# Attention scores written to HBM in four row quarters, with the last transfers and the routing plan reordered, in a one-core language-model tower

## The chip, the cores and the metric

The kernel runs on one core of a Trainium2 chip. The metric is device time in microseconds, from launch to end. The engines are named as in the profile: PE (TensorE matrix products), DVE (VectorE), ACT (ScalarE), POOL (GpSimd) and SP (SyncE, which here only waits and issues DMA transfers).

## The reference

32 sequences of 128 tokens, width 192, go through three layers:

```python
h = token_layer(x, mask, graph)        # embed, mix by graph, dense, LayerNorm
h = h + attention(layernorm(h))        # 12 heads of 64, a band of 65 neighbours
h = h + experts(layernorm(h))          # 8 experts, each token goes to its best 2

# attention: for each offset di in -32 .. 32
d = einsum('bhnd,bhnd->bhn', Q, roll(K, -di, axis=2))
band[..., di] = where((pos + di >= 0) & (pos + di < N), d, 0)
scores = pad(band, 63 zeros)           # 65 band values, then 63 zeros
out = softmax(scores) @ V              # column j of the band meets row j of V
```

Query row n therefore needs only the products with key columns n-32 to n+32, and they have to be turned from a diagonal into 65 straight columns. The router takes the two largest logits of eight; the two experts' outputs are mixed by the softmax of the two.

## The kernel before

The program has two stages on the same core, each written out by hand for every engine: nothing but the order of the code decides what an engine does next, and semaphores join the engines.

**Attention stage.** A step s handles one sequence (a pair p = s // 2 shares the projections). For sequence n: PE makes all 128 x 128 products of each head (`scores`, L1198), ACT copies them into `score` (L621), SP writes them to an HBM scratch, `shear` (`write_scores`, L273), and reads them back with a row pitch one element longer, which turns diagonals into columns (`read_band`, L280), into `prob`. A slot of `shear` has 32 zero pad columns and 128 score columns. Then DVE takes the band's maximum (`maximum`, L886), POOL subtracts it (`subtract_max`, L461), ACT takes the exponential (`exps`, L629), DVE normalises (`normalise`, L894), ACT fills the 63 equal columns (`fill`, L637), PE turns the probabilities (`turn_prob`, L1213), weighs V (`weigh`, L1222) and makes the output rows (`output`, L1239). DVE adds the residual and takes the statistics (`residual2`, L909), POOL makes 1/sigma (`rstd2_`, L472), DVE normalises (`norm2`, L924); PE turns the rows and makes the router's logits (`turn_x2` L1249, `router` L1257), and DVE copies them (`take_logits`, L934).

Sequences are routed in six batches (`BATCHES`): `choose` (DVE, L938) finds the two experts of each token, `rank` (PE, L1264) counts the tokens ahead, `place` (DVE, L970) makes each token's slot, and `scatter(n)` (POOL, L478) writes the 2 x 128 entries of sequence n into `slots` with two indirect DMAs. Batch 3 is sequences 22 to 25, batch 4 is 26 to 29, batch 5 is 30 and 31.

Two steps run between others in the loop: one expert's up-projection weights are split into a rounded part and a remainder (`load_raw` SP L301, `high_raw` ACT L672, `low_raw` POOL L466, `store_split` SP L310), and finished rows are stored (`store_h2` L290, `store_x2` L295).

A loop writes steps 0 to 29. The last two sequences, 30 and 31, are written out by hand behind it on each engine: SP L395-413, POOL L568-580, ACT L767-806, DVE L1075-1103, PE L1365-1402. Behind that DVE works out the plan, 20 small dependent operations (L1105-1136): how many tiles of 128 tokens each expert has (`tiles`), their running sum (`upto`, in three doubling steps), the row in `slots` of each of 71 tiles (`row_of`) and its expert (`expert_of`).

**Expert stage.** SP waits for the plan and for all 64 scatters (`fetched`, L1475), and loads each tile's token list; POOL gathers the tokens' rows, PE runs the up projection, the turn and the down projection of tile after tile, and POOL adds the results to the output.

The lines on SP around sequences 30 and 31, where the diff starts:

```python
            write_scores(B - 2)
            store_h2(NP - 3)
            load_raw(RAW_AT[B - 2])
            store_x2(NP - 3)
            write_scores(B - 1)
            read_band(B - 2)
            read_band(B - 1)
```

## Time and profile before

| what | us |
|---|---|
| three runs | 899.75, 901.29, 901.68 (median 901.29) |
| the profiled execution, its own time | 899.94 |
| its span, first to last instruction | 897.9 |
| PE busy in the span | 796.5 (89%) |
| DVE, ACT, POOL busy | 561.3, 436.5, 479.6 |
| attention stage, up to the last scatter's issue | 0 to 557 |
| expert stage | 560 to 898 |

Some 2 us lie around the span. A row of the timeline gives the start, the duration, the engine, the line, the operation with out<-in, how many are merged into it (x2), and in brackets the idle time before it and what ended that. SPq rows are SP's DMA issues: their duration is that of the issue, not of the transfer. In the critical chain, work is followed back from the last instruction.

### The profile page before, as it was taken

Reading aid. Unit: us, or ns where it says so; the run is one execution under the profiler, and the core shown is the slowest. Engines: PE = TensorE matmul, PEld = TensorE weight load, DVE = VectorE, ACT = ScalarE, POOL = GpSimd, SP = SyncE. Lnnn points to the kernel's source line nnn. Section 1 sums busy time; section 2 is a strip of 40 time slices with the busy share of each in tenths; the row PEclk is TensorE's granted clock in tenths of the full one; section 3 lists DMA queues with packets and bytes.
Section 4 is the critical chain, followed back from the end, with each engine's and each line's share of the span. In section 5 each row is a group of like instructions: output and inputs, shape, how many; then the busy total and the mean of one; then the engine's idle time right before and its main releaser. Section 6 shows DMA issues by size and latency. Waiting matters only on the chain.

```text
span 897.9 us, 19640 instructions
## 1 busy us (share of the span) xinstructions
PE 796.5 (89%) x6264; PEld 737.0 (82%) x6264; DVE 561.3 (63%) x1435; ACT 436.5 (49%) x873; POOL 479.6 (53%) x466
## 2 busy tenths in 40 slices
PE   1387999999999999999999851699999999999995
PEld 1376999999898999988898751598999999999994
DVE  3644777766886778766864576655555555555553
ACT  3124555565565555555555543344444444444441
POOL 4455443554357556665635356446656665665543
PEclk9988999999999999999999985699999999999998
DMA  8114546554565657466547785679432333333210
GB/s 202 44 51 138 143 130 162 151 144 117 148 169 122 162 121 171 139 136 117 139 104 165 143 199 142 185 176 244 62 56 51 53 52 53 54 56 53 37 16 0
DMA packets 167097, 103.40 MB, mean 115 GB/s; under 512 B 76650, under 2 KB 154668, under 8 KB 167002
## 3 DMA queue, kind: packets, MB, share of 16 engines
q1 hardware_dynamic: 148874, 81.89, 37.0%
q0 software_dynamic: 17216, 17.92, 11.2%
q10 hardware_dynamic: 912, 2.36, 1.0%
q8 instruction: 56, 0.92, 0.5%
q14 instruction: 39, 0.32, 0.2%
HBM read 52.45 MB, written 51.28 MB: 116 GB/s over the span
## 4 chain that ended last, share of the span: by engine, by line
PE 68%; DVE 11%; DMA 7%; POOL 6%; issue 6%; ACT 1%; SPq 1%; POOLq 0%; DVEq 0%; ACTq 0%
PE ps_h L1653 13%; PE ps_y L1676 13%; PE ps_r L1185 9%; PE ps_o L1242 5%; PE ps_hT L1665 5%; PE ps_r L1193 5%; PE ps_s L1209 4%; PE ps_o L1234 4%; PE ps_r L1219 3%; POOL slots L484 2%; DMA prob<-shear 2%; PE ps_m L1164 2%; PE ps_m L1156 2%; DMA w_dense<-in_dense_b 1%; DMA ffn_x<-x_rows,ffn_pair 1%
## 5 line engine op out<-in xcount | busy, mean ns | idle before, releaser
L1522 POOL DMA_INDIRECT out_rows<-ffn_yw,ffn_pair x71 | 112.0, 1578 | 117.3 <-DMA out_rows<-ffn_yw,ffn_pair 66.4
L1653 PE MATMUL ps_h<-w_in_all,ffn_xT 128*128 (+1 forms) x710 | 144.4, 349 | 0.5 <-issue 0.5
L1653 PEld LDWEIGHTS ps_h<-w_in_all,ffn_xT 128*128 128x128 f32 (+1 forms) x710 | 114.7, 191 | 17.9 <-issue 0.9
L1596 DVE TENSOR_TENSOR ffn_y_part<-ps_y,ffn_out_b 128x192 f32<-128x192 f32 x71 | 25.4, 357 | 132.1 <-PE ps_y L1676 132.1
L1560 ACT ACTIVATE ffn_hT_hi<-ps_hT 128x512 fp32r<-128x512 f32 (+1 forms) x142 | 61.9, 488 | 84.4 <-PE ps_hT L1665 84.4
L464 POOL TENSOR_TENSOR prob<-prob,band_max 128x780 f32<-128x780 f32 x32 | 48.9, 1530 | 91.3 <-DVE band_max L892 91.2
L1552 ACT ACTIVATE ffn_h<-ps_h 128x768 f32<-128x768 f32 x71 | 57.7, 812 | 80.3 <-PE ps_h L1653 79.1
L1676 PE MATMUL ps_y<-w_out,ffn_hT_hi 128*128 x426 | 93.0, 354 | 0.7 <-ACT ffn_hT_hi L1560 0.7
L1510 POOL DMA_INDIRECT ffn_x<-x_rows,ffn_pair x71 | 77.4, 1090 | 27.1 <-issue 20.7
L585 ACT ACTIVATE score<-ps_s 128x1024 f32<-128x1024 f32 x64 | 51.9, 812 | 81.1 <-PE ps_s L1209 81.1
L484 POOL DMA_INDIRECT slots<-entry,pos x64 | 65.7, 1027 | 18.6 <-issue 18.1
L1193 PE MATMUL ps_r<-w_v,xT 128*128 128x384 f32 (+1 forms) x320 | 73.9, 361 | 1.0 <-DVE probT L810 0.9
L1589 DVE TENSOR_TENSOR ffn_hT_lo<-ps_hT,ffn_hT_hi 128x512 fp32r<-128x512 f32 (+1 forms) x142 | 72.6, 553 | 3.2 <-ACT ffn_hT_hi L1560 1.1
L1185 PE MATMUL ps_r<-xT,w_q 128*128 128x256 f32 (+1 forms) x480 | 72.4, 299 | 2.0 <-DVE xT L871 2.0
L1676 PEld LDWEIGHTS ps_y<-w_out,ffn_hT_hi 128*128 128x128 f32 x426 | 72.1, 189 | 1.0 <-issue 0.9
L1242 PE MATMUL ps_o<-w_o,oT 128*128 128x192 f32 x384 | 69.1, 330 | 2.7 <-ACT oT L585 2.7
L1185 PE MATMUL ps_r<-xT,w_k 128*128 128x256 f32 (+1 forms) x480 | 68.6, 291 | 1.2 <-ACT v L585 1.2
L1219 PE MATMUL ps_r<-ident,prob 128*128 128x128 f32 x384 | 59.5, 282 | 9.6 <-DVE prob L907 6.4
L1185 PEld LDWEIGHTS ps_r<-xT,w_q 128*128 128x128 f32 (+1 forms) x480 | 63.3, 198 | 4.7 <-issue 4.7
L1242 PEld LDWEIGHTS ps_o<-w_o,oT 128*128 128x128 f32 x384 | 61.7, 190 | 3.3 <-ACT oT L585 3.3
L1185 PEld LDWEIGHTS ps_r<-xT,w_k 128*128 128x128 f32 (+1 forms) x480 | 62.3, 194 | 2.0 <-ACT v L585 1.5
L1676 PE MATMUL ps_y<-w_out,ffn_hT_lo 128*128 x426 | 60.2, 277 | 0.0
(179 smaller groups left out, 1664.8 us busy)
## 6 DMA issues: line engine op xcount, KB each, us to landing
shear<-score SPq DMA_DIRECT2D x32, 768.0 KB, 5.1
prob<-shear SPq DMA_DIRECT2D x32, 390.0 KB, 4.2
w_in_all<-w_up SPq DMA_DIRECT2D x8, 1152.0 KB
w_out<-in_wout SPq DMA_DIRECT2D x8, 576.0 KB, 11.8
up_raw<-in_wi SPq DMA_DIRECT2D x8, 384.0 KB
w_up<-up_hi SPq DMA_DIRECT2D x8, 384.0 KB
w_up<-up_raw SPq DMA_DIRECT2D x8, 384.0 KB
w_up<-up_hi SPq DMA_DIRECT2D x16, 192.0 KB
```

Of the source, the lines that this page charges most:

```text
L484: pool.indirect_dma_start(slots, bass.IndirectOffsetOnAxis(ap=pos[:, c, n:n + 1], axis=0), entry[:, c, n, :], None).then_inc(scattered, 16)
L1185: mm = pe.matmul(bank[:, h * 2 * S:(h + 1) * 2 * S], w_split[m][0:n, cw, c0:c0 + P], xT[p % 3][0:n, cx, :], start=i == 0, stop=i == len(TE ...
L1193: mm = pe.matmul(bank[:, 0:A // 2], xT[p % 3][0:k, cx, j * S:(j + 1) * S], w_v[0:k, cw, half * (A // 2):(half + 1) * (A // 2)], start=i == ...
L1219: mm = pe.transpose(bank[:, (h % 4) * S:(h % 4 + 1) * S], prob[:, t % 3, h], ident[:])
L1242: mm = pe.matmul(ps_attn, oT[:, c, :], w_o[:, c, :], start=c == 0, stop=c == AC - 1)
L1510: pool.indirect_dma_start(x[k][:], None, x2_rows, bass.IndirectOffsetOnAxis(ap=token(t), axis=0), bounds_check=T - 1, oob_is_err=False).th ...
L1522: pool.indirect_dma_start(out, bass.IndirectOffsetOnAxis(ap=token(t), axis=0), yw[t % 3][:], None, bounds_check=T - 1, oob_is_err=False, c ...
L1552: act.activation(h[t % 2][:], ps_h[t % 2][:, 0:F], ACT.Gelu).then_inc(gelu_done, 1)
L1560: act.activation(hT_hi[:, c0:c1, :], ps_hT[:, c0 * P:c1 * P].rearrange("p (c s) -> p c s", s=P), ACT.Copy).then_inc(hT_high, 1)
L1589: dve.tensor_tensor(hT_lo[:, c0:c1, :], ps_hT[:, c0 * P:c1 * P].rearrange("p (c s) -> p c s", s=P), hT_hi[:, c0:c1, :].bitcast(f32), ALU.s ...
L1653: mm = pe.matmul(ps_h[t % 2][:, c0:c1], xT[k][0:n, cx, :], w_in[0:n, bass.ds(e, 1), cw, c0:c1].rearrange("p o f -> p (o f)"), start=i == 0 ...
L1676: mm = pe.matmul(ps_y[:, 0:n], hT[:, c, :], w_out[:, bass.ds(e, 1), c, 0:n].rearrange("p o n -> p (o n)"), start=c == 0 and hT is hT_hi, s ...
```

## The change

- `write_scores` issues four DMAs of 32 query rows in place of one of 128. Each carries only the columns that a band of its rows can reach: 64, 96, 96 and 64 of 128. The waits on `shear_out` count four transfers.
- SP, at sequences 30 and 31: the score writes and both band reads come first; the stores of pair 13, the weight split and the load of the first up-projection weights come later.
- POOL: two more scatters stand ahead of the last `rstd2_`, and `low_raw` stands two steps later. ACT: `high_raw` stands behind the last `exps`.
- DVE: `place` of batch 3 stands in one piece ahead of `residual2` of sequence 28, `take_logits(13)` stands ahead of `maximum(30)`, and `place` of batch 4 ahead of `residual2(31)`. PE: `rank` of batch 4 stands ahead of `output(31)`.
- The plan: the running sum takes two operations (a product with a triangular mask, a sum) in place of seven, the rows are made ahead of the experts, and SP waits for the first 12 of 16 steps only.

```diff
+WRITES = P // HALF
-PLAN_OPS = 20
+ROW_OPS, PLAN_OPS = 12, 16
...
@@ write_scores, read_band (SP)
-                sp.dma_start(shear[s % 2, 0:P * PITCH].rearrange("(n h m) -> n h m", h=NH, m=SLOT)[:, :, HALF:SLOT],
-                             score[:, s % 2]).then_inc(shear_out[s % 2], 16)
+                rows = shear[s % 2, 0:P * PITCH].rearrange("(n h m) -> n h m", h=NH, m=SLOT)
+                for r in range(0, P, HALF):
+                    c0, c1 = max(r - HALF, 0), min(r + 2 * HALF, S)
+                    sp.dma_start(rows[r:r + HALF, :, HALF + c0:HALF + c1], score[r:r + HALF, s % 2, :, c0:c1]
+                                 ).then_inc(shear_out[s % 2], 16)
...
-                sp.wait_ge(shear_out[s % 2], 16 * (s // 2 + 1))
+                sp.wait_ge(shear_out[s % 2], WRITES * 16 * (s // 2 + 1))
@@ behind the loop (SP)
             write_scores(B - 2)
-            store_h2(NP - 3)
-            load_raw(RAW_AT[B - 2])
-            store_x2(NP - 3)
             write_scores(B - 1)
             read_band(B - 2)
             read_band(B - 1)
-            store_split(RAW_AT[B - 2])
+            store_h2(NP - 3)
+            store_x2(NP - 3)
+            load_raw(RAW_AT[B - 2])
             load_out(0)
-            load_up(0)
             load_out(1)
             store_h2(NP - 2)
             store_x2(NP - 2)
+            store_split(RAW_AT[B - 2])
             load_out(2)
             load_out(3)
+            load_up(0)
@@ behind the loop (POOL)
-            for n in range(20, 22):
+            for n in range(20, 23):
                 scatter(n)
             subtract_max(B - 2)
-            low_raw(RAW_AT[B - 2])
+            scatter(23)
             rstd2_(NP - 2)
             subtract_max(B - 1)
-            for n in range(22, 25):
+            low_raw(RAW_AT[B - 2])
+            for n in range(24, 26):
                 scatter(n)
             rstd2_(NP - 1)
-            for n in range(25, B):
+            for n in range(26, B):
                 scatter(n)
@@ the plan (DVE)
-            step_of(dve.tensor_copy(upto[0][:], tiles[:]))
-            for i in range(3):
-                d = 1 << i
-                step_of(dve.tensor_copy(upto[i + 1][:, 0:d], upto[i][:, 0:d]))
-                step_of(dve.tensor_tensor(upto[i + 1][:, d:NE], upto[i][:, d:NE], upto[i][:, 0:NE - d], ALU.add))
+            step_of(dve.tensor_tensor(spread[:], upper[:], tiles[:].unsqueeze(1).broadcast_to([P, NE, NE]), ALU.mult))
+            step_of(dve.tensor_reduce(upto[:], spread[:], AX.X, ALU.add))
...
@@ sync_part of the expert stage
-            sp.wait_ge(planned, PLAN_OPS)
+            sp.wait_ge(planned, ROW_OPS)
```

The orders of the engines, at three places. DVE from the maximum of sequence 30's band (`band_max`, L888) to the first sum of its normalisation (`band_sum`, L897); `pick` to `entry` are `place` of batch 3, `logits` is `take_logits(13)`. Before:

```order
L888 TENSOR_REDUCE band_max<-prob 128x12
L892 TENSOR_SCALAR band_max_0<-band_max 128x12
L989 TENSOR_TENSOR pick<-where,is 128x32
...
L996 TENSOR_TENSOR entry<-entry,e_gap 128x4
L810 COPY logits<-ps_m 128x16
L917 TENSOR_TENSOR h<-ps_o,h_res 128x192
L919 BN_STATS stats<-h 128x6
L923 BN_AGGR mv<-stats 128x2
L897 TENSOR_REDUCE band_sum<-prob 128x12
```

and now:

```order
L817 COPY probT<-ps_r 128x512
L817 COPY logits<-ps_m 128x16
L895 TENSOR_REDUCE band_max<-prob 128x12
L899 TENSOR_SCALAR band_max_0<-band_max 128x12
L924 TENSOR_TENSOR h<-ps_o,h_res 128x192
L926 BN_STATS stats<-h 128x6
L930 BN_AGGR mv<-stats 128x2
L904 TENSOR_REDUCE band_sum<-prob 128x12
```

The seven operations from `pick` to `entry` have gone from between the two, and the copy of the logits now stands ahead of the maximum.

PE from the turn of sequence 31's probabilities (`prob`) to the turn of its normalised rows (`x`); `is_any` is `rank` of batch 4, `w_o,oT` is `output(31)`. Before:

```order
L1219 MATMUL ps_r<-ident,prob 128x128 x12
L1234 MATMUL ps_o<-probT,v 64x128 x12
L1242 MATMUL ps_o<-w_o,oT 128x192 x6
L1270 MATMUL ps_m<-is_any,before 128x40
...
L1254 MATMUL ps_m<-ident,x 96x128 x4
```

and now:

```order
L1225 MATMUL ps_r<-ident,prob 128x128 x12
L1240 MATMUL ps_o<-probT,v 64x128 x12
L1276 MATMUL ps_m<-is_any,before 128x40
...
L1248 MATMUL ps_o<-w_o,oT 128x192 x6
L1260 MATMUL ps_m<-ident,x 96x128 x4
```

The output rows of sequence 31 now stand behind the ranking of batch 4.

POOL from the subtraction for sequence 31 (`prob`) to the last scatter; `ve` and `rstd` are `rstd2_(15)`, `up_raw` is `low_raw`. Before:

```order
L464 TENSOR_TENSOR prob<-prob,band_max_1 128x12x65
L484 DMA slots<-entry,pos 33920x2 x6
L474 TENSOR_SCALAR ve<-mv 128x2
L476 TENSOR_TENSOR rstd<-ve,minus_half 128x2
L484 DMA slots<-entry,pos 33920x2 x14
```

and now:

```order
L470 TENSOR_TENSOR prob<-prob,band_max_1 128x12x65
L475 TENSOR_TENSOR up_raw<-up_raw,up_hi 65x768
L490 DMA slots<-entry,pos 33920x2 x4
L480 TENSOR_SCALAR ve<-mv 128x2
L482 TENSOR_TENSOR rstd<-ve,minus_half 128x2
L490 DMA slots<-entry,pos 33920x2 x12
```

Twelve scatter DMAs stand behind the last `rstd`, where fourteen stood.

## Rows read from the trace of the kernel before

**Rows 1.** Busy time by stretch: us and (instructions) of each engine, clock, DMA share, GB/s.
```profile
100.00:150.00 50.00, 50.00 (x442) 46.44 (x442) 35.61 (x81) 28.84 (x55) 26.25 (x26) 1.00 0.56 151
540.00:560.00 20.00, 2.69 (x14) 2.09 (x12) 11.08 (x45) 8.71 (x9) 14.07 (x13) 0.50 0.60 148
```
**Rows 2.** Waits by engine and line: total us, times, longest.
```profile
DVE band_max L888 <- DMA prob<-shear: 18.8, 8, 4.4
```
**Rows 3.** Timeline of PE, DVE and ACT around the maximum of sequence 30.
```profile
513.04 1.06 PE L1261 MATMUL ps_m<-w_router,x2T 96*128 96x8 f32 x8
514.38 0.96 DVE L888 TENSOR_REDUCE band_max<-prob 128x12 f32<-128x780 f32 x1 [3.84 <-DMA prob<-shear]
517.94 0.19 ACT L635 ACTIVATE e_zero<-band_max 128x12 f32<-128x12 f32 x1
519.95 0.93 DVE L897 TENSOR_REDUCE band_sum<-prob 128x12 f32<-128x780 f32 x1
```
**Rows 4.** Timeline of DVE and PE behind two late bands, in the loop.
```profile
424.50 0.97 DVE L888 TENSOR_REDUCE band_max<-prob 128x12 f32<-128x780 f32 x1 [4.38 <-DMA prob<-shear]
426.33 0.96 PE L1219 MATMUL ps_r<-ident,prob 128*128 128x128 f32 x4 [2.17 <-DVE qk_odd L810]
483.58 0.97 DVE L888 TENSOR_REDUCE band_max<-prob 128x12 f32<-128x780 f32 x1 [3.27 <-DMA prob<-shear]
485.40 0.66 PE L1219 MATMUL ps_r<-ident,prob 128*128 128x128 f32 x4 [1.06 <-DVE qk_odd L810]
```
**Rows 5.** Timeline of POOL: the last rstd2_, the first and the last of 14 scatters.
```profile
537.40 0.22 POOL L474 TENSOR_SCALAR ve<-mv 128x2 f32<-128x2 f32 x1 [4.64 <-DVE mv L923]
538.62 1.06 POOL L484 DMA_INDIRECT slots<-entry,pos  x1 [0.19 <-DVE entry L995]
556.78 0.95 POOL L484 DMA_INDIRECT slots<-entry,pos  x1 [0.30 <-issue]
```
**Rows 6.** Timeline of DVE: first of the plan's seven sums, its rows, the wait behind.
```profile
548.82 0.31 DVE L1120 COPY upto<-tiles 128x8 f32<-128x8 f32 x1
...
554.18 0.20 DVE L1133 TENSOR_SCALAR row_of<-row_f 128x71 int32<-128x71 f32 x1
559.75 1.92 DVE L1574 MEMSET ffn_x<- 128x256 f32 x7 [4.84 <-DMA slots<-entry,pos]
```
**Rows 7.** Timeline of SP's DMA issues, odd step 29.
```profile
483.94 0.55 SPq L277 DMA_DIRECT2D shear<-score  x1
488.36 0.36 SPq L286 DMA_DIRECT2D prob<-shear  x1
```
**Rows 8.** Busy time by stretch: pad writes (128 B packets), score write (512 B packets).
```profile
21.00:22.00 1.00, 1.00 (x5) 1.00 (x4) 0.00 (x0) 0.97 (x2) 0.00 (x0) 1.00 0.93 115
486.00:487.00 1.00, 1.00 (x9) 1.00 (x9) 0.00 (x0) 0.63 (x1) 1.00 (x2) 1.00 1.04 292
```
**Rows 9.** Timeline of SP's DMA issues, even step 18.
```profile
319.91 0.52 SPq L277 DMA_DIRECT2D shear<-score  x1
320.47 0.94 SPq L306 DMA_DIRECT2D up_raw<-in_wi  x1
...
326.30 0.36 SPq L286 DMA_DIRECT2D prob<-shear  x1
```
**Rows 10.** Timeline of SP: the write of sequence 31, the reads of 30 and 31.
```profile
502.69 0.52 SPq L277 DMA_DIRECT2D shear<-score  x1
503.38 7.94 SPq L286 DMA_DIRECT2D prob<-shear  x2
```
**Rows 11.** Timeline of ACT, PE and DVE at high_raw, output(30) and output(31).
```profile
505.69 0.83 ACT L585 ACTIVATE up_hi<-up_raw 65x768 fp32r<-65x768 f32 x1
526.74 0.87 ACT L585 ACTIVATE oT<-ps_o 128x512 f32<-128x512 f32 x2
534.03 2.22 PE L1242 MATMUL ps_o<-w_o,oT 128*128 128x192 f32 x12 [0.53 <-ACT oT L585]
534.70 0.19 DVE L966 TENSOR_TENSOR is_any<-is 128x32 bf16<-128x32 f32 x1
```

More of the change, by code:

```diff
@@ L166, in attention_part @@
         tiles = sb("tiles", [P, NE])
-        upto = [sb(f"upto{k}", [P, NE]) for k in range(4)]
+        upto = sb("upto", [P, NE])
+        upper = sb("upper", [P, NE, NE])
+        spread = sb("spread", [P, NE, NE])
         jump = sb("jump", [P, NE])
@@ L623, in scores @@
                 if u == 0 and n >= 2:
-                    act.wait_ge(shear_out[n % 2], 16 * (n // 2))
+                    act.wait_ge(shear_out[n % 2], WRITES * 16 * (n // 2))
                 act.wait_ge(score_mm, 2 * n + u + 1)
@@ L778, in scalar_part @@
             o_t(B - 4, 1)
-            high_raw(RAW_AT[B - 2])
             turned(B - 3, 0)
@@ L790, in scalar_part @@
             exps(B - 1)
+            high_raw(RAW_AT[B - 2])
             o_t(B - 2, 0)
@@ L1074, in vector_part, with step_of, per_expert @@
                         choose(CHOOSE_AT[s])
+            planned = [0]
+            def step_of(ins):
+                planned[0] += 1
+                ins.then_inc(plan, 1)
+                dve.wait_ge(plan, planned[0])
+            def per_expert(t_):
+                return t_[:].unsqueeze(1).broadcast_to([P, TILES, NE])
+            step_of(dve.tensor_tensor(upper[:], expert_no[:].unsqueeze(2).broadcast_to([P, NE, NE]),
+                                      expert_no[:].unsqueeze(1).broadcast_to([P, NE, NE]), ALU.is_ge))
             maximum(B - 3)
@@ L1079, in vector_part @@
             values(B - 2, 0)
-            place(IN_STEPS - 1, True, False)
+            place(IN_STEPS - 1, True, True)
             residual2(B - 4)
@@ L1083, in vector_part @@
             turned(B - 3, 1)
+            take_logits(NP - 3)
             maximum(B - 2)
-            place(IN_STEPS - 1, False, True)
-            take_logits(NP - 3)
             residual2(B - 3)
@@ L1096, in vector_part @@
             choose(IN_STEPS)
+            place(IN_STEPS, True, True)
             residual2(B - 1)
-            place(IN_STEPS, True, True)
             norm2(NP - 1)
@@ L1103, in vector_part @@
             place(IN_STEPS + 1, True, True)
-            planned = [0]
-            def step_of(ins):
-                planned[0] += 1
-                ins.then_inc(plan, 1)
-                dve.wait_ge(plan, planned[0])
-            def per_expert(t_):
-                return t_[:].unsqueeze(1).broadcast_to([P, TILES, NE])
             dve.wait_ge(rank_free, len(BATCHES))
@@ L1119, in vector_part @@
             step_of(dve.tensor_reduce(tiles[:], over[:], AX.X, ALU.add))
[L1120 to L1124 removed]
+            step_of(dve.tensor_tensor(spread[:], upper[:], tiles[:].unsqueeze(1).broadcast_to([P, NE, NE]), ALU.mult))
+            step_of(dve.tensor_reduce(upto[:], spread[:], AX.X, ALU.add))
             step_of(dve.tensor_scalar(jump[:], tiles[:], float(-P), float(REGION), ALU.mult, ALU.add))
             step_of(dve.tensor_tensor(passed[:], tile_no[:].unsqueeze(2).broadcast_to([P, TILES, NE]),
[L1127 to L1129 removed]
+                                      per_expert(upto), ALU.is_ge))
             step_of(dve.tensor_tensor(jumps[:], passed[:], per_expert(jump), ALU.mult))
@@ L1133, in vector_part @@
             step_of(dve.tensor_scalar(row_of[:], row_f[:], float(NOWHERE), None, ALU.min))
+            assert planned[0] == ROW_OPS, planned[0]
+            step_of(dve.tensor_reduce(owner[:], passed[:], AX.X, ALU.add))
+            step_of(dve.tensor_scalar(expert_of[:], owner[:], float(NE - 1), None, ALU.min))
             step_of(dve.tensor_tensor(changed[:], owner[:, 1:TILES], owner[:, 0:TILES - 1], ALU.is_gt))
@@ L1397, in tensor_part @@
                 weigh(B - 1, u)
+            rank(IN_STEPS, NP - 2)
             output(B - 1)
-            rank(IN_STEPS, NP - 2)
             turn_x2(NP - 1, NP, IN_STEPS + 1)
```

3 lines of the change are left out of this document (removed).

## The prediction

> **What bounds the kernel now.** I first read the busy time by stretches. In the middle of the attention loop PE is busy for the whole stretch at full clock [rows 1]: there only work taken off PE counts, and the change takes none. From 540 to 560 us, ahead of the expert stage, PE is busy for 2.7 of 20 us [rows 1]. So the change can earn in two places: in the loop where a late band makes PE wait, and between the last scores and the first expert tile; the expert stage itself is not touched and shifts as a whole.
>
> For the loop I read the waits. DVE waited 18.8 us, 8 times, for a band to come back from HBM [rows 2]; 3.84 of these belong to sequence 30 [rows 3], so some 15.0 us in 7 waits are the loop's. The timeline tells what such a wait costs PE: 4.38 us on DVE became 2.17 on PE, and 3.27 became 1.06 [rows 4]: 3.23 of 7.65, or 0.42 us of PE for one of DVE.
>
> For the tail I read the critical chain and then the timelines. The chain goes from the late band of sequence 30 through its softmax and the last two sequences' outputs to POOL's scatters: 14 are issued in a row from 538.62 to 556.78 behind the last 1/sigma [rows 5], and the expert stage starts when the last of them has landed, at 559.75 [rows 6]. The plan's rows were ready at 554.38 [rows 6].
>
> **The change, part by part.** *The write in quarters, odd step.* Now the write is issued at 483.94 and its landing lets the read go at 488.36: 4.42 us [rows 7]. The 786 kB take 2.69 us at 292 GB/s [rows 8], so 1.73 us are issue and landing. Packets of 512 B took 16 x 512 x 1.04 / 292 = 29.2 ns of an engine, those of 128 B 16 x 128 x 0.93 / 115 = 16.6 ns [rows 8]. On a line between the two, 256 B cost 20.8 and 384 B 25.0. Each of 16 DMA engines has 24 packets of each quarter: 24 x (20.8 + 25.0 + 25.0 + 20.8) = 2.20 us in place of 96 x 29.2 = 2.80, so 0.6 us saved. The page on DMA of the Trainium skill ("DMA: Bandwidth & Descriptors", Specifications) speaks against the short packets: below 512 B an engine does a read-modify-write and misses line rate. The trace agrees that they miss the rate (115 GB/s against 292), not that they take longer each; by the rule at its worst the 0.6 us would be zero.
>
> The issue is new four times. A quarter's issue lies between 0.36 us (the read, as many packets as a whole write) [rows 7] and 0.94, what the issue right behind a score write took [rows 9]; I take 0.45, since the whole took 0.55 [rows 7]. The last quarter then starts 3 x 0.5 = 1.5 us late and ends at 1.5 + 1.73 + 0.50 = 3.7; the packets allow 1.73 + 2.20 = 3.9. So the read goes after 3.9 instead of 4.4: 0.5 earlier. With 0.94 it would be 3 x 0.99 + 1.73 + 0.50 = 5.2, 0.8 later; if packets cost by their bytes alone, 1.0 earlier.
>
> *Even step.* Up to four more issues stand between write and read on SP; in step 18 the read goes 6.39 us after the write, and the first of the four alone takes 0.94 [rows 9]. Four of 0.94 behind four of 0.5 make 5.8: still below this step's 6.4, but above the 4.4 of a write alone. I take zero here.
>
> *In the loop together:* 7 late bands, each 0 to 0.5 us earlier; with 0.35 on average that is 2.4 us on DVE and, by 0.42, **1.0 us** on PE. Ends: all 15.0 us gone, -6.3; all 15 even bands 1 us later, 15 x 0.42 = +6.3. Where bands are in time, PE's own work hides the edit; without that cover each band would cost its full lateness.
>
> *The band of sequence 30.* Its read went at 503.38, just behind the write of 31 at 502.69 [rows 10], and the band was there at 514.38 [rows 3]: 11.0 us, sharing the queue with that write, the stores and a weight load. Now the write of 31 starts no later than 502.69, and its four issues end by 504.7, where the read goes. It loses the stores ahead of it and 38% of the write. Its own 96 packets an engine need 2.0 us by the 260 B packet's place on the line, and with 1.73 for issue and landing the earliest end is 508.4; the same 11.0 us again would be 515.7. Stores and weights gone, I expect it well below the middle. Yet **DVE cannot use it then**: the copy of pair 13's logits now stands ahead of the maximum, and PE's router product for it ends at 514.10 [rows 3]. So the maximum starts at about 514.3 as before: a wait on PE takes the place of the wait on DMA. Gain here: 0.
>
> *`place` out of the way.* The exponential's last piece ended at 518.13, yet the normalisation began at 519.95 [rows 3], since batch 3's `place` stood between. It now runs ahead of the residual of sequence 28, where DVE waits for PE anyway. Gain: **1.8 us**.
>
> *`high_raw` moved.* It takes 0.83 us of ACT [rows 11] and now stands right ahead of the copies of oT for sequence 30, which began directly behind the exponential [rows 11]; output(30), the router and the turn of 31 follow in line. Loss: **0.8 us**.
>
> *`rank` ahead of output(31).* Output(31) began at 534.03, while `is_any`, for which the ranking waits, was done at 534.89 [rows 11]. On the same scale `is_any` comes 0.8 later, at 535.7; with an allowance of 0.4 us for the ranking's five short products, output(31) starts at 536.1, 2.1 later than before (the 0.8 included). Against the 1.8 gained, residual, 1/sigma and the first of the last scatters come **0.3 us later**. The earlier `place` of batch 4 buys nothing, since the scatters wait behind 1/sigma anyway.
>
> *Two scatters less in the last row.* Fourteen took 13 intervals in 18.16 us, 1.40 each [rows 5]. Two less: **-2.8 us**. The two go into POOL's 4.64 us of idle time ahead of the last 1/sigma [rows 5], beside `low_raw`; without that idle time they would cost their 2.8 again. Entries of sequences 30 and 31 must be placed by the ninth of the twelve, 8 x 1.40 = 11.2 us after the first; before, the plan that follows them was in its fourth step at 548.82 [rows 6], 10.2 us after the first scatter, so they were placed in time and should be again.
>
> *The plan.* Seven sums of at most 0.31 us each [rows 6], 2.2 in all at most, become two, and two expert steps move behind the rows. Rows come earlier and gain nothing: they were ready 5.4 us ahead of the scatters' landing [rows 6], and with the scatters 2.5 sooner they would be 2.9 ahead even if nothing were shortened. Without that cover what the plan saves would count. The mask is one more operation of at most 0.31 us, ahead of DVE's waits. The stores, the split and the loads of weights that SP issues later are first wanted when the scatters have landed, some 557; the last of them in line, the first expert's up weights (1.35 MB, an estimate of 4.6 us at 292 GB/s), now stand behind the split, which follows the softmax of 31 by some 3 us, near 530.
>
> **Sum:** tail +0.3 - 2.8 = -2.5, loop -1.0: -3.5 us. Against the profiled execution's own 899.94 that is 896.4; it lies 1.35 below the median of the runs shown, 901.29, so for the median I say **897.8**. The tail's ends: -0.7 if the band of 30 is late again and takes the 1.8, -4.6 if the two moves of 2.1 cost nothing. About 0.2%, 1.8 us, is what a measurement of this kernel tells from no change.
>
> **Rivals.** *The quarters hold the bands up (slower).* SP must issue three DMAs more before each read. Each even band 1 us later than DVE needs it gives +6.3, less 2.5: +3.8, 905.1. It decides from 0.4 us of lateness on average (2.5 / 6.3). For it: the 0.94 us issues behind a score write [rows 9]. Against: a quarter has a quarter of the packets. "DMA: Bandwidth & Descriptors" (Rules for kernel authors) of the Trainium skill stands with this rival: transfers of disjoint partition parts serialize, one 128-partition transfer is better. No run so far shows a split one.
>
> *The tail gives its gain back (no change).* The band of sequence 30 lands after 514.3, or the last landings take longer: -0.7 and little in the loop, 900.4. For it: bands took 11 us here.
>
> *The loop's late bands mostly go.* -5 and -2.5: 893.8. For it: less traffic ahead of every read. Against: slow reads also met scatters, which stay.
>
> *The early band counts in full.* Landing at 508 instead of 514.38 gives 5.9 more than forecast: 891.9. The order of DVE and the router's end [rows 3] speak against it.
>
> **How the numbers follow.** Forecast 43% (895.5 to 899.4), late bands go 20%, early band in full 5%, tail gives back 20%, quarters hold up 12%. Faster by over 0.2%: 43 + 20 + 5 = 68%; same 20%; slower 12%. The range 892.5 to 901.5 leaves out the slower case and most of the 5%.
>
> **What would show it.** Write to read in odd steps near 3.9 us; the maximum of 30 directly behind the logits' copy, with no DMA wait; its normalisation 1.8 earlier; output(31) behind the ranking; 12 scatters at the end, the last landing near 557; the plan still waited out. Wrong if issues of quarters near 0.9 us, more DMA waits on `band_max`, or a maximum of 30 well ahead of 514 appear.

## The result and the profile after

The change made the kernel slower: 908.84 us (median of 4 runs, 907.84 to 910.28) against 901.28 (899.75 to 901.68). The ratio is 1.0091, 95% interval 1.006 to 1.0122. The forecast was 897.8, with a range to 901.5. The profiled execution took 907.84 us, its span 905.7 (897.9 before).

Read along the span, the two profiles, one execution each, differ by this much (each place is the same instruction in both; the change's time less that of before):

| place | before | after | difference |
|---|---|---|---|
| write of scores 28 issued | 470.74 | 469.83 | -0.9 |
| write of scores 30 issued | 497.67 | 500.06 | +2.4 |
| router of pair 13 ends (PE) | 514.10 | 518.05 | +3.95 |
| last scatter issued (POOL) | 556.78 | 556.51 | -0.3 |
| last scatter landed (DVE clears `ffn_x`) | 559.75 | 565.18 | +5.4 |
| first up projection (PE) | 570.48 | 577.48 | +7.0 |
| span | 897.9 | 905.7 | +7.8 |

So 3.95 us were lost up to the router of pair 13, the tail won 4.2 back up to the last scatter's issue, and 5.7 were lost between that issue and its landing. The second tile's gather lost 1.5 more. How much of the 3.95 is the change's own, one pair of executions can't tell; the experiments come back to it.

**The loop.** The waits of DVE on bands and the issues of the quarters, in the list of waits (total us, times, longest) and the view of the quarters' line (ns, shortest/median/longest):

```profile
DVE band_max L895 <- DMA prob<-shear: 17.2, 7, 5.0
```
```profile
L283 SPq DMA_DIRECT2D shear<-score x128: 549/622/992, 62.5 to 506.0; - x128
```

A quarter takes SP 0.62 us, not 0.45, and the four some 2.6. Here are the even step 28 and the odd step 29 on SP (start, duration; beside [rows 7]), and POOL's scatters beside step 28, first and last of four:

```profile
469.83 2.69 SPq L283 DMA_DIRECT2D shear<-score  x4
472.56 0.64 SPq L312 DMA_DIRECT2D up_raw<-in_wi  x1
...
477.21 0.36 SPq L292 DMA_DIRECT2D prob<-shear  x1
...
483.02 2.56 SPq L283 DMA_DIRECT2D shear<-score  x4
487.48 0.37 SPq L292 DMA_DIRECT2D prob<-shear  x1
```
```profile
470.03 1.07 POOL L490 DMA_INDIRECT slots<-entry,pos  x1 [0.17 <-issue]
...
473.93 0.96 POOL L490 DMA_INDIRECT slots<-entry,pos  x1 [0.30 <-issue]
```

Step 29 lets its read go 4.46 us after the write began, where it was 4.42: nothing won, nothing lost. Step 28 takes 7.38 where it took 5.14; before:

```profile
470.74 0.55 SPq L277 DMA_DIRECT2D shear<-score  x1
...
475.88 0.36 SPq L286 DMA_DIRECT2D prob<-shear  x1
```

Over steps 8 to 29 the odd ones have a median of 4.48 us (4.42 before), the even ones 6.77 (5.14 before), counted from the write's first issue to the issue of the read that waits for its landing. The even steps are not all alike: 14, 16, 18, 22, 24 and 28 take 6.8 to 7.6, while 8, 10, 20 and 26 take 4.5 to 4.9 and step 12 takes 6.2.

What the late band 28 costs in this execution stands on DVE and PE, beside [rows 4]; the matmuls behind it show the clock:

```profile
484.40 0.97 DVE L895 TENSOR_REDUCE band_max<-prob 128x12 f32<-128x780 f32 x1 [5.01 <-DMA prob<-shear]
486.23 0.66 PE L1225 MATMUL ps_r<-ident,prob 128*128 128x128 f32 x4 [2.81 <-DVE qk_odd L817]
486.82 1.94 PE L1191 MATMUL ps_r<-xT,w_k 128*128 128x256 f32 x10
488.69 2.62 PE L1240 MATMUL ps_o<-probT,v 128*64 128x128 f32 x24
...
508.25 3.77 PE L1248 MATMUL ps_o<-w_o,oT 128*128 128x192 f32 x12 [2.16 <-ACT oT L592]
```

The same from before:

```profile
485.99 1.46 PE L1185 MATMUL ps_r<-xT,w_k 128*128 128x256 f32 x10
487.38 1.53 PE L1234 MATMUL ps_o<-probT,v 128*64 128x128 f32 x24
...
505.85 2.22 PE L1242 MATMUL ps_o<-w_o,oT 128*128 128x192 f32 x12 [2.16 <-ACT oT L585]
```

PE idles 2.81 us instead of 1.06, and then runs slower: 24 products take 2.62 us instead of 1.53. In the stretches (us and instructions of each engine, granted clock, DMA share, GB/s), the first row is of after, the second of before:

```profile
488.00:492.00 4.00, 4.00 (x32) 3.60 (x32) 2.42 (x5) 2.50 (x7) 3.24 (x4) 0.63 0.93 270
```
```profile
488.00:492.00 4.00, 4.00 (x40) 3.81 (x37) 2.35 (x6) 2.23 (x6) 3.22 (x4) 1.00 0.71 173
```

A mean of 0.63 is a mix of the two levels, 1.2 and 2.4 GHz. The output of sequence 28 also ran largely at the low one: 3.77 us instead of 2.22, at a mean of 0.57 from 508.25 to 512.

**The tail up to the last scatter** went as forecast or better. On DVE, ACT, PE and POOL, beside [rows 3, 5, 11]:

```profile
518.08 0.17 DVE L817 COPY logits<-ps_m 128x16 f32<-128x16 f32 x1 [3.59 <-PE ps_m L1267]
518.17 0.95 DVE L895 TENSOR_REDUCE band_max<-prob 128x12 f32<-128x780 f32 x1
...
521.94 0.97 DVE L904 TENSOR_REDUCE band_sum<-prob 128x12 f32<-128x780 f32 x1 [0.84 <-ACT e_zero L642]
```
```profile
528.32 0.83 ACT L592 ACTIVATE up_hi<-up_raw 65x768 fp32r<-65x768 f32 x1
529.05 0.85 ACT L592 ACTIVATE oT<-ps_o 128x512 f32<-128x512 f32 x2
```
```profile
537.24 0.19 PE L1276 MATMUL ps_m<-is_any,before 128*128 128x40 bf16 x1 [1.45 <-DVE is_any L973]
...
537.38 2.20 PE L1248 MATMUL ps_o<-w_o,oT 128*128 128x192 f32 x12
```
```profile
540.73 0.22 POOL L480 TENSOR_SCALAR ve<-mv 128x2 f32<-128x2 f32 x1 [4.67 <-DVE mv L930]
...
541.94 1.16 POOL L490 DMA_INDIRECT slots<-entry,pos  x1 [0.19 <-issue]
...
556.51 0.97 POOL L490 DMA_INDIRECT slots<-entry,pos  x1 [0.30 <-issue]
```

The maximum of 30 follows the logits' copy with no wait for a transfer, and the normalisation is 2 us nearer to the router's end (521.94 - 518.05 = 3.9, before 519.95 - 514.10 = 5.85).

**Behind the last scatter** the time goes again. DVE, which waits for the landing, SP's late transfers, and ACT, which waits for the second weights (beside [rows 6]):

```profile
565.18 1.92 DVE L1580 MEMSET ffn_x<- 128x256 f32 x7 [8.26 <-DMA slots<-entry,pos]
```
```profile
527.38 0.37 SPq L304 DMA_DIRECT2D x_rows<-x  x1
...
534.22 1.22 SPq L368 DMA_DIRECT2D w_out<-in_wout  x2
538.37 0.37 SPq L375 DMA_DIRECT2D w_in_all<-w_up  x1
...
544.95 9.36 SPq L368 DMA_DIRECT2D w_out<-in_wout  x4
```
```profile
555.50 1.16 ACT L592 ACTIVATE w_out<-w_out 128x1152 fp32r<-128x1152 f32 x1 [6.32 <-DMA w_out<-in_wout]
...
564.85 1.16 ACT L592 ACTIVATE w_out<-w_out 128x1152 fp32r<-128x1152 f32 x1 [0.54 <-DMA w_out<-in_wout]
```

From issue to landing the last scatter needs 8.7 us; it needed 3.0. The stretches show what ran beside it: after has its DMA engines a quarter busy from 528 to 532 and then mostly full until 560 (0.79 to 1.26 in stretches of 4 us); before they were full from 524 and nearly empty from 552. Three stretches of after, then the same of before:

```profile
528.00:532.00 4.00, 3.94 (x32) 3.52 (x33) 3.44 (x5) 2.93 (x7) 2.60 (x2) 0.94 0.24 66
...
552.00:556.00 4.00, 0.00 (x0) 0.00 (x0) 3.73 (x9) 0.51 (x1) 3.09 (x4) 0.50 1.11 245
556.00:560.00 4.00, 0.00 (x0) 0.00 (x0) 0.82 (x4) 0.66 (x1) 1.18 (x2) 0.50 1.11 198
```
```profile
528.00:532.00 4.00, 4.00 (x34) 3.83 (x32) 2.65 (x9) 1.70 (x3) 3.07 (x4) 1.00 1.05 304
...
552.00:556.00 4.00, 0.00 (x0) 0.00 (x0) 2.67 (x8) 1.79 (x2) 3.08 (x4) 0.50 0.16 39
556.00:560.00 4.00, 0.00 (x0) 0.00 (x0) 0.25 (x1) 1.16 (x1) 1.43 (x2) 0.50 0.01 1
```

The second weights' loads stand behind a store of x2 that waits for the last but one normalisation (527.38), and the first expert's up weights went out at 538.37 instead of 523.77.

### The profile page after: what moved, and what is told of

Read it like the earlier page. It is cut to its first block, busy times and chain, and to the rows that moved or that the text cites. A ratio compares the mean times of both kernels' runs of the same rounds, so it can differ in the third digit from the quotient of the medians.

```text
span 905.7 us, 19732 instructions
## 1 busy us (share of the span) xinstructions
PE 801.8 (89%) x6264; PEld 741.7 (82%) x6264; DVE 559.4 (62%) x1431; ACT 436.3 (48%) x873; POOL 477.0 (53%) x466
## 4 chain that ended last, share of the span: by engine, by line
PE 70%; DMA 9%; DVE 8%; issue 4%; POOL 3%; SPq 3%; ACT 1%; POOLq 0%; DVEq 0%; ACTq 0%
PE ps_y L1682 12%; PE ps_h L1659 11%; PE ps_r L1191 10%; PE ps_o L1248 6%; PE ps_r L1199 6%; PE ps_s L1215 5%; PE ps_o L1240 4%; PE ps_hT L1671 4%; PE ps_r L1225 4%; DMA out_rows<-ffn_yw,ffn_pair 3%; PE ps_m L1170 2%; DMA prob<-shear 2%; PE ps_m L1162 2%; DMA w_dense<-in_dense_b 1%; PE ps_m L1267 1%
```

## The experiments

The first theory was that the late weights cost the time, the rival that the quarters do. All ratios are to the kernel before, timed on the same chip in the same comparison; its medians there lie from 900.1 to 902.2 us. A ratio is the one on record and not the quotient of two medians, from which it differs by up to a quarter of a per cent (e1 1.0028, e7 1.0161 by medians).

| kernel | median us | ratio | 95% |
|---|---|---|---|
| the change | 908.84 | 1.0091 | 1.006 to 1.0122 |
| e1 whole write | 903.88 | 1.0051 | 1.0025 to 1.0077 |
| e2 quarters alone | 907.28 | 1.0073 | 1.0041 to 1.0106 |
| e3 loads first | 904.59 | 1.0049 | 1.0022 to 1.0075 |
| e4 SP's tail and raw split as before | 907.31 | 1.0054 | 1.002 to 1.0088 |
| e5 whole write, loads first | 898.78 | 0.9992 | 0.997 to 1.0015 |
| e6 whole write, SP as before | 900.46 | 0.9994 | 0.9975 to 1.0013 |
| e7 four full writes of 32 rows | 914.61 | 1.0136 | 1.011 to 1.0163 |
| e8 two halves | 900.84 | 1.0005 | 0.9985 to 1.0025 |
| e9 four full writes by heads | 905.98 | 1.0043 | 1.0017 to 1.0069 |
| e10 quarters in odd steps | 901.35 | 0.9994 | 0.9969 to 1.0019 |
| e11 quarters in even steps | 907.86 | 1.0073 | 1.0045 to 1.0102 |
| e12 seventh load sooner | 900.64 | 0.998 | 0.9953 to 1.0006 |
| e13 quarters, read first | 911.68 | 1.0108 | 1.0072 to 1.0144 |
| e14 read first | 911.03 | 1.0105 | 1.0061 to 1.0149 |
| e15 quarters, scatters in odd steps | 905.25 | 1.0047 | 1.002 to 1.0074 |
| e16 read first, loads first | 908.97 | 1.0088 | 1.0054 to 1.0123 |
| e17 loads first, scatters of 28 later | 898.6 | 0.9992 | 0.9964 to 1.002 |
| e18 scatters of 28 later | 903.59 | 1.0032 | 1.0006 to 1.0058 |

### Which part costs: e1 to e6

**e1**, the change with the one write of before:

```diff
-                for r in range(0, P, HALF):
-                    c0, c1 = max(r - HALF, 0), min(r + 2 * HALF, S)
-                    sp.dma_start(rows[r:r + HALF, :, HALF + c0:HALF + c1], score[r:r + HALF, s % 2, :, c0:c1]
+                sp.dma_start(rows[:, :, HALF:SLOT], score[:, s % 2]
```

> The change with each score write as one transfer of all 128 columns again; all else as changed. Late loads (the weights that SP now issues late keep the DMA engines busy until 565, so the last scatters land 8.6 us after their issue instead of 3.0): that stays, only the loop and sequence 30 change, so no better than -4 against the changed kernel, 904 to 908, with the last scatters still landing 6 us or more after their issue. Quarters (issue on SP, 0.62 us each, makes even bands late, PE idles and its granted clock falls): all of the loss goes, 900 or less.

Measured 903.88 us, ratio 1.0051: 0.4% under the change, still above the kernel before; the last scatter still landed 7.8 us after its issue. **e2**, the kernel before with the quarters alone (the same lines the other way round):

> The kernel before with the score writes in four quarters, nothing else. Late loads: the order of the weights is that of before, so 900 to 902, the last scatters landing about 3 us after their issue. Quarters: 4 us or more slower than before, 905 to 909, with the band of sequence 28 about 1.7 us later on DVE and PE's clock at 0.5 behind that wait.

Measured 907.28, ratio 1.0073. The quarters alone are a loss, but not the only one; here the last scatter landed 3.2 us after its issue. **e3**, the change with the second weights' loads ahead of the stores that wait:

```diff
             load_raw(RAW_AT[B - 2])
-            load_out(0)
-            load_out(1)
+            for e in range(7):
+                load_out(e)
             store_h2(NP - 2)
...
-            for e in range(4, NE):
-                load_out(e)
+            load_out(7)
```

> The change with the down-projection weights of experts 0 to 6 issued right behind the band reads, the stores of pair 13 and the raw weights, ahead of the store of pair 14's normalised rows and the split, on which SP waits. Late loads: DMA engines are fed from 520 to 535, the last scatters land about 3 us after their issue, and 5 to 7 us come back: 902 to 904. Quarters: less than 2 us, 907 or more.

Measured 904.59, ratio 1.0049. The last scatter was issued at 559.84 and landed 3.0 us later, as in the kernel before:

```profile
562.84 1.92 DVE L1577 MEMSET ffn_x<- 128x256 f32 x7 [2.58 <-DMA slots<-entry,pos]
```

**e4**, the change with SP's last transfers, `high_raw` and `low_raw` where they stood before:

```diff
-            write_scores(B - 1)
-            read_band(B - 2)
-            read_band(B - 1)
             store_h2(NP - 3)
-            store_x2(NP - 3)
             load_raw(RAW_AT[B - 2])
+            store_x2(NP - 3)
+            write_scores(B - 1)
+            read_band(B - 2)
+            read_band(B - 1)
...
```

> The change with SP's order at sequences 30 and 31, and high_raw and low_raw, as before; quarters, scatters, place, logits, rank and plan as changed. Late loads: the weights are issued as before, so the last scatters land about 3 us after their issue; the band of 30 comes late again and gives 1 to 2 us back: 901 to 904. Quarters: still 906 or more.

Measured 907.31, ratio 1.0054. So neither theory holds alone. **e5** joins e1 and e3 (edits as there), **e6** joins e1 and e4:

> The changed kernel with one 128-column write a step and, behind the last two reads of bands, load_raw(15), then the second weights' loads 0 to 6 ahead of the stores that wait. If the quarters (5.0 us between 908.84 and 903.88) and the late loads (4.2 us between 908.84 and 904.59) are separate causes, both gains add: some 899.7 us, 2 us under the kernel before, with the last scatter landed (the clearing of ffn_x on DVE) by 560. Rival: the two gains are largely one thing (PE's clock after a band that comes late near 486 us), and the kernel stays at 902 to 904.

> The kernel before with the moves on DVE, POOL and PE and the shorter plan alone: one write a step, SP's last transfers and the two halves of the raw scatter where they were before. If the late loads are what is left of the loss in the kernel with one write (903.88), this kernel has them at their old place and gains by the moves: 898 to 900 us. Rival: the moves themselves do not pay (what they gain is taken back by the last weights' loads or by the wait for the scattered rows), then 901 to 903.

Measured 898.78 (0.9992) and 900.46 (0.9994): both as the kernel before. Within their intervals of some 0.3% the effects add. The quarters cost 0.40% in the change (1.0091 to 1.0051), 0.57% with the loads first (1.0049 to 0.9992), 0.60% with SP's tail as before (1.0054 to 0.9994), 0.73% in the kernel before. The late loads cost 0.59% with whole writes (e1 to e5) and 0.42% with quarters (change to e3); SP's old tail gives back about the same (0.57% and 0.37%). What is left, the moves on DVE, POOL and PE and the shorter plan, is worth nothing measurable in e6. In e5 they show, and are given back: the last scatter is issued 4.4 us sooner than before, but lands 5.7 us after it instead of 3.0.

```profile
552.33 0.98 POOL L484 DMA_INDIRECT slots<-entry,pos  x1 [0.30 <-issue]
```
```profile
558.06 1.92 DVE L1574 MEMSET ffn_x<- 128x256 f32 x7 [5.32 <-DMA slots<-entry,pos]
```

Busy DMA engines are not the whole of a late landing: in e5 their share is 0.03 in its last 4 us.

```profile
554.00:558.00 4.00, 0.00 (x0) 0.00 (x0) 0.00 (x0) 0.93 (x1) 0.00 (x0) 0.50 0.03 7
```

In e4 and e6, with SP's tail as before, the last scatter landed 4.0 and 4.5 us after its issue.

Where the quarters' loss sits, the profiles show only when many are read together. From the write of 28 to the end of the router of pair 13, five kernels with quarters in even steps take 46.8 to 50.6 us (the change 48.2, e2, e3, e4, e11), five with one write a step 43.2 to 47.2 (before 43.4, e1 47.2, e5, e6, e12). e1, with no quarter, lost almost as much there as the change, at the lower clock behind band 28: a single pair of executions does not price an edit.

### Why quarters cost: e7 to e11

**e7** keeps the four issues and gives every quarter all 128 columns, **e8** makes two writes of 64 rows, columns 0 to 96 and 32 to 128; both stand on the kernel before with quarters (e2), e7:

```diff
-                    c0, c1 = max(r - HALF, 0), min(r + 2 * HALF, S)
+                    c0, c1 = 0, S
```

and for e8:

```diff
-                for r in range(0, P, HALF):
-                    c0, c1 = max(r - HALF, 0), min(r + 2 * HALF, S)
+                for r in range(0, P, 2 * HALF):
+                    c0, c1 = max(r - HALF, 0), min(r + 3 * HALF, S)
```

> The kernel before with four writes of 32 rows a step, each of all 128 columns: four issues, the bytes and the packets of the kernel before. If the quarters cost by the number of transfers and by SP's time to issue them (0.62 us each), it is as slow as the four quarters alone: 905 to 909 us (907.28 there). Rival: they cost by their shorter runs of 256 and 384 bytes, which make more time per byte; then it stands near the kernel before, 900 to 903 us.

> The kernel before with two writes of 64 rows a step, columns 0 to 96 and 32 to 128: two issues instead of four, runs of 384 bytes, a quarter of the bytes left out. If the cost goes with the number of issues, a third of that of the quarters: some 903 us. If it goes with runs shorter than 512 bytes, 905 to 908 us. If fewer bytes gain anything at all once issues are few, under 901 us.

Measured 914.61 (1.0136), above both expectations, and 900.84 (1.0005). The narrower columns are a gain (e7 to e2: 0.6%), not the cost; splitting the rows costs more than that in four and nothing measurable in two. But e8's profile, of its slowest execution (904.69), shows a step 28 of 7.94 us and a wait of 7.03 us for its band, more than in the change: beside the scatters two writes can be as late as four, and one late step does not settle the median. Is it the number of transfers or their 32 rows? **e9** splits by heads:

```diff
-                for r in range(0, P, HALF):
+                for r in range(0, NH, NH // WRITES):
...
+                    sp.dma_start(rows[:, r:r + NH // WRITES, HALF:SLOT], score[:, s % 2, r:r + NH // WRITES]
```

> The kernel before with four writes a step, split by heads: each moves 3 heads of all 128 rows, all 128 columns. Issues, bytes and packets are those of the four full writes of 32 rows (ratio 1.0136 to the kernel before); only the number of rows in a transfer differs. If the cost is that of four transfers in place of one, it comes out as there: 911 to 916 us, with 5.8 us from the write's issue to the read's in odd steps. If a transfer of 32 rows is what is slow, it stands between 900 and 905 us, with some 4.4 to 4.9 us in odd steps.

Measured 905.98 (1.0043): between the two expectations. The odd steps tell the two apart. Step 29 in e7, then in e9 (SP, as above; 5.81 and 4.46 us, the medians of the odd steps 5.82 and 4.16):

```profile
492.01 3.02 SPq L281 DMA_DIRECT2D shear<-score  x4
497.82 0.37 SPq L290 DMA_DIRECT2D prob<-shear  x1
```
```profile
487.27 2.02 SPq L280 DMA_DIRECT2D shear<-score  x4
491.73 0.36 SPq L289 DMA_DIRECT2D prob<-shear  x1
```

With the same bytes and the same four issues, transfers of 32 rows need 1.66 us more than transfers of all rows, which alone are even a little faster than one whole write (4.16 to 4.42). But e9 loses too, in its even steps: 7.0 to 8.2 us in 14, 16, 18, 22 and 28 (its profile, too, is of its slowest execution, 911.71). The Trainium skill's page "DMA: Bandwidth & Descriptors" (Rules for kernel authors) says that transfers to disjoint partition halves serialize and that one of 128 partitions is better. e8, which writes in halves, though of fewer bytes, shows no loss (1.0005); e7, with quarters of all bytes, agrees (1.0136).

**e10** uses the quarters in odd steps alone, **e11** in even steps alone (`s % 2 == 0`):

```diff
+                if s % 2 == 1:
+                    for r in range(0, P, HALF):
...
+                else:
                     sp.dma_start(rows[:, :, HALF:SLOT], score[:, s % 2]
```

> The kernel before with the four quarters in the odd steps alone, one whole write in the even ones. If the cost of the quarters sits in the even steps (write to read 5.1 us before, 6.8 to 7.8 with quarters, beside 4.42 and 4.47 in odd ones), it runs as the kernel before: 899 to 902 us. Rival: every step pays for its issues, then half of the 7.3 ten-thousandths of the quarters alone: 903 to 905 us.

> The kernel before with the four quarters in the even steps alone, one whole write in the odd ones. If the cost sits in the even steps, where SP also issues the raw weights' load and the two stores of x2 behind the write: all of it, 905 to 908 us, band 28 late by 4.5 us or more on DVE (3.27 before). Rival: half of it, 903 to 905 us.

(The 7.3 ten-thousandths of the first are thousandths: 1.0073.) Measured 901.35 (0.9994) and 907.86 (1.0073, as the quarters everywhere). The cost is that of the even steps, all of it.

### What is special about the even steps: e13 to e15, e18

Between write and read of an even step SP issues the raw weights' load and two stores; and POOL scatters in some steps, just then. **e13** puts the read ahead of SP's other transfers, with quarters; **e14** is its control, with a whole write:

```diff
+                    if s < B:
+                        read_band(s)
                     if s in RAW_AT:
                         load_raw(RAW_AT[s])
                     if 0 <= q < NP:
                         store_x2(q)
-                    if s < B:
-                        read_band(s)
```

> The kernel before with the four quarters, and in even steps SP issues the read of the band ahead of the raw weights' load and the two stores of x2, which before stand between write and read. If those transfers, sharing the queue with the quarters, are what makes the even steps slow, their write to read time falls to the 4.5 us of the odd steps and the kernel loses the 6 us of the quarters: 898 to 902 us. If POOL's scatters are enough by themselves, the even steps stay at 6.5 us or more and the time at 905 to 908 us.

> The control: the kernel before with one whole write a step and the same order of read and other transfers. The even steps go from 5.1 to 4.4 us, but the raw load and the stores start some 5 us later. If the even steps' bands were what the kernel waits for, up to 2 us faster (899); if the later raw load makes the split late, 902 to 905 us.

Both orders are much slower by themselves (911.68 and 911.03): in the control the raw load of step 28 goes out at 480.64 instead of 471.34; what of it costs 1% was not followed. With this order the quarters add nothing to the time (1.0108 against 1.0105), so slow even steps do not always reach it. For the steps themselves, step 28 answers the question. e13 on SP (its slowest execution, 916.7), with nothing between write and read:

```profile
475.66 2.67 SPq L281 DMA_DIRECT2D shear<-score  x4
483.09 0.39 SPq L290 DMA_DIRECT2D prob<-shear  x1
```

It still takes 7.43 us, and 4.5 in steps 8, 10 and 26, which have no scatters; in the control, with one write beside the same scatters, it takes 4.52 (though its steps 14 to 24, where the raw load now falls elsewhere, take up to 8.1). SP's own transfers between write and read are not needed for the slow step. **e15** takes the scatters away from the even steps:

```diff
-SCATTER_AT = {**{n + 14: (n,) for n in range(8)}, 22: (8, 9), 23: (10, 11), 24: (12, 13), 25: (14, 15),
-              28: (16, 17), 29: (18, 19)}
+SCATTER_AT = {15: (0, 1), 17: (2, 3), 19: (4, 5), 21: (6, 7), 23: (8, 9, 10, 11), 25: (12, 13, 14, 15),
+              29: (18, 19)}
...
-            for n in range(20, 22):
+            for n in (16, 17, 20, 21):
```

> The kernel before with the four quarters, and POOL's scatters of the even steps 14 to 24 and 28 moved into odd steps and, those of 28, behind the loop. If scatters beside the quarters and SP's other transfers are what makes the even steps slow, steps 14 to 28 show 4.5 to 5.0 us like steps 8, 10 and 26, band 28 comes no later than before and the kernel loses most of the 6 us: 899 to 903 us (POOL's later work in odd steps may cost some of it). If it is SP's own transfers, they stay at 6.8 to 7.8 us and the time at 905 to 908 us.

Measured 905.25 (1.0047, against 1.0073 in e2; the two intervals overlap). Step 28 on SP:

```profile
474.68 2.60 SPq L281 DMA_DIRECT2D shear<-score  x4
...
479.20 0.36 SPq L290 DMA_DIRECT2D prob<-shear  x1
```

4.52 us, with SP's three other transfers between, where it was 7.79 in e2; DVE waits 1.12 us for that band instead of 4.71. Steps 14, 16, 18 and 22 take 4.9 to 6.0 instead of 6.8 to 7.5; step 24, right behind the four sequences scattered in 23, stays at 6.9. The time itself comes back at most in part: POOL's longer rows of scatters in odd steps bring new waits (2.12 us for band 29), and moving the scatters of 28 costs something by itself (e18 below); no run makes e15's moves with whole writes. For the steps, the change's own trace agrees: in its six slow ones a scatter is issued within 0.8 us of the first quarter, in step 20 only 2.6 us behind it, and that step takes 4.93 (in e13 it takes 6.62 even so). So it is scatters under way together with the quarters that make most of these steps slow; that steps 12 and 20 reach 6 us in some runs without scatters of their own stays unexplained. How the two meet inside the DMA engines the runs don't show. The Trainium skill's page "DMA: Bandwidth & Descriptors" (Queues, rings and completion order) says that a transfer's completion on an engine comes only after all earlier writes of that engine, of other queues too; that would fit quarters that finish behind scatters, and no run here tests it.

**e18** moves only the scatters of step 28 behind the loop, in the kernel before:

```diff
-              28: (16, 17), 29: (18, 19)}
+              29: (18, 19)}
...
-            for n in range(20, 22):
+            for n in (16, 17, 20, 21):
```

> The kernel before with nothing changed but the two scatters of step 28, moved behind the loop. If they make band 28 late by themselves, DVE's wait falls from 3.27 to 1 to 2 us, and the time by 1 to 2 us, to 898 to 900. If it takes quarters beside them, the wait stays near 3 us and the time within 0.2% of the kernel before.

Measured 903.59 (1.0032). The wait for band 28 is gone, and that for band 30, beside whose read the scatters now run until 510 (504 before), has grown from 3.84 to 9.53 us:

```profile
482.63 0.97 DVE L888 TENSOR_REDUCE band_max<-prob 128x12 f32<-128x780 f32 x1 [0.35 <-DMA prob<-shear]
...
520.56 0.97 DVE L888 TENSOR_REDUCE band_max<-prob 128x12 f32<-128x780 f32 x1 [9.53 <-DMA prob<-shear]
```

Both expectations missed. In this execution scatters held up a band without quarters as well: its write to read time stays 5.13 us, but the read lands 4.8 us after its issue instead of 7.7. What is won there is lost at band 30. Why so much is open: in e17, with the same scatters and SP's new tail, the maximum of 30 waits for no transfer.

### Towards a faster kernel: e12, e16, e17

**e12** is e5 with the last of the second weights' loads, `load_out(7)`, sooner (the expectations call it the seventh); **e16** adds the read-first order of e14 to it, **e17** the scatters' move of e18 (both diffs above):

```diff
             load_up(0)
+            load_out(7)
             store_h2(NP - 1)
             store_x2(NP - 1)
-            load_out(7)
```

> The kernel with one write a step and the loads first (898.78), with the seventh load of the second weights also ahead of the last stores of h2 and x2 instead of behind them. There it was issued at 545.9 and its split waited until 557.1, and the last scatter, issued at 552.3, landed 5.7 us later. If the transfers still under way are what holds the scatter's landing, it lands 1 to 2 us sooner: 896.5 to 898.5 us. Rival: the landing does not depend on them, 898 to 900 us.

> The kernel with one write a step, the loads first and the seventh load sooner (ratio 0.998), with the band's read ahead of SP's other transfers in even steps too. If the earlier read brings band 28 sooner, 1 to 2 us under it: 897 to 899 us. If the later raw loads and x2 stores cost as much, no change: 899 to 902 us.

> One write a step, the loads first, the seventh load sooner (ratio 0.998 to the kernel before), and the two scatters of step 28 behind the loop. If the scatters are what makes band 28 late, DVE waits for it 1 to 2 us instead of 3.7, PE does not wait there and keeps its clock, and the kernel stands at 896 to 899 us. Rival: the scatters, now beside the reads of bands 30 and 31, make band 30 as late as band 28 was: 900 to 903 us.

Measured 900.64 (0.998), 908.97 (1.0088) and 898.6 (0.9992). In e12 the last scatter still lands 6.0 us after its issue (553.52 to 559.49), with the DMA engines nearly idle from 556 to 559 (share 0.01): neither that load nor busy engines at the end hold it, and what does is open. e16 pays what e14 pays. None is proven faster than the kernel before: e12's interval ends at 1.0006.

## Why the prediction was wrong

**The step that failed: even step zero.** I reasoned from SP's issues, 0.5 and 0.94 us each, against the 6.4 us of step 18, and found the quarters below it. Step 18 was the second slowest even step of the loop's later part; the median was 5.14. With quarters it was 6.77, and all of their cost is that of the even steps (e10 0.9994, e11 1.0073). What stretched most of them was not SP's issuing but landing beside POOL's scatters (e13, e15). The 7 us of steps 14 to 28 came from a resource that I had in the rows and did not price: my third rival says that slow reads also met scatters.

**The second: the cover of the late loads.** "First wanted when the scatters have landed, some 557" was true as a due time, and I checked none of the transfers against it but the first expert's up weights, near 530, as the last in line. They went out at 538.37, four of the second weights behind them at 544.95, and ended near 565. With them the last scatter landed late too: 8.7 us where I had left 3.0 unchanged, and 3.0 again with the loads first (e3). Moving them cost 0.4 to 0.6% (e1 to e5, change to e3); by what path is in part open, since e5 still lands at 5.7.

**The factor of PE.** I took 0.42 us of PE for one of DVE, a mean over two bands [rows 4]. The same rows give a better reading, and after's band 28 agrees with it: 4.38 - 2.17, 3.27 - 1.06 and 5.01 - 2.81 are all 2.2, and so are 6.31 - 4.11 (e3) and 7.03 - 4.83 (e8). The first 2.2 us are covered, and beyond them every us counts in full, in some executions with PE's lower clock behind it. A rise of 1.7 in the wait was 1.75 on PE, not 0.7.

**The quarter's issue** was mis-sized: 0.62 us, not 0.45. The last starts 1.9 us after the first, and the odd steps' 0.5 us is gone (4.48 and 4.42). e10 confirms that it is worth nothing either way. That short packets save time was right in sign: 5.82 us in odd steps with all columns, 4.47 without.

**The size of a visible change**, 0.2%, was too fine: even beside 19 to 31 runs of the kernel before, the intervals reach 0.2 to 0.4% to either side.

**The -1.0 in the loop** seems to be there at the write of 28 (-0.9), but kernels with the loop of before reach that write anywhere from 470.28 (e1) to 472.48 (e6): no evidence.

**Right:** the maximum of 30 is gated by the logits, so the early band gained 0; `place` 2.0 (1.8 forecast); `high_raw` lies in the path with its 0.83; the plan is hidden (its rows at 555.4, the landing at 565.2). From the router of pair 13 to the last 1/sigma it is 0.6 us less (540.73 - 518.05 against 537.40 - 514.10), where I had 0.3 more; the twelve scatters are 1.32 apart and take 14.57 instead of 18.16 us, -3.6 (-2.8 forecast). The tail's -2.5 was -4.2 up to the last issue.

**The rivals.** The result's size is near that of "the quarters hold the bands up" (905.1, 12%), but its mechanism, three more issues on SP, is not what the runs show, and a part of the loss lies behind the last scatter, where it kept a gain of 2.5: the nearness is luck. "The last landings take longer" was listed with no change; it came on top.

## What to carry to other kernels

Price a split transfer by its landing beside whatever else the DMA engines carry at that moment, step by step, and not by the issuing queue alone; a write that is faster alone (e9's odd steps, 4.16 us against 4.42) can be slower beside scatters (7.0 to 8.2 us). Before moving a load later behind a store that waits, look where the DMA engines' idle time will fall: here they stood mostly idle at 528 to 532, and the same bytes then ran beside the one small transfer that the next stage waits for. A wait behind a cover is not worth a mean factor: take the cover off, and count the rest in full. And read several kernels' profiles at a place before calling a difference there the edit's.

## What the runs showed of the hardware

- Four transfers of 32 rows took 5.82 us from first issue to the issue of the read that waits for them, four of 3 heads by 128 rows 4.16, with the same bytes and packets; one whole transfer 4.42 (medians of odd steps, e7, e9, before).
- Some 2.2 us of PE idle time ahead of output(28) were followed by the full clock (2.22 us: before, e4, e5, e10, e11, e12, e18) or by the lower for most of it (3.6 to 3.9: the change, e1, e2, e3, e6, e8, e17). Behind band 28 the granted clock was 0.50 for some 3 us in e1, after 1.82 us of idle PE, and in e11, after 3.36; it stayed at 1.00 in e12, after 1.51. What decides is open. In the 30 runs of the kernel before beside e1 the mean granted clock ranges from 0.956 to 0.967 and goes with the span (correlation -0.75).
